# Second attention: the output bias in a TensorE product, the masked keys on ScalarE, the PSUM banks dealt out anew

## The edit

The output bias is no longer added to the residual by GpSimd (and no longer multiplied by the gate ahead of the loop): TensorE adds it to the output product, as identity times `bo1`, in the same PSUM accumulation. The masked keys are no longer made by one VectorE operation over 384 columns, but by four ScalarE operations of 96 columns, one a head, with the mask as scale and the masked bias as bias. The key product moves from bank 0 to bank 1 and the softmax sums from bank 1 to bank 0. VectorE's order changes: the statistics of x2 come first, then a wait for the sums, then x3, the reciprocal, and the statistics of x3.

```diff
@@ -166,6 +166,7 @@
         wo1 = sb("wo1", [P, D])
         bq1 = sb("bq1", [P, 1])
         bk1 = sb("bk1", [P, 1])
+        bk4 = sb("bk1_of_head", [P, GH])
         bv1 = sb("bv1", [P, 1])
         bv1b = sb("bv1_columns", [P, D])
         bo1 = sb("bo1", [P, D])
...
@@ -607,11 +608,6 @@
                     wait_free(pool, s["xq4_made"], b)
                     apart(pool)
                     g.tensor_scalar(n4, z4[t.ring(12, 4)], FP8_TOP, 0.0, ALU.mult, ALU.mult).then_inc(s["n4_made"], 1)
-                if (b := t.at(3)) is not None:
-
-                    pool.wait_ge(s["xn3_made"], b + 1)
-                    g.tensor_tensor(XR[:, bass.ds(b, 1), :].rearrange("q o d -> q (o d)"),
-                                    XR[:, bass.ds(b, 1), :].rearrange("q o d -> q (o d)"), bo1[:, :], ALU.add).then_inc(s["x2b_made"], 1)
                 if (b := t.at(0)) is not None:
                     gather(b, t.par(0), t.chunk)
                 if (b := t.at(15)) is not None:
...
@@ -750,6 +746,15 @@
                     wait_edge(act, t, s["num_mm"], b - 1)
                     A.activation(PT1[t.par(6)].rearrange("q (g w) -> q g w", g=NG), PS[:, 4:4 + NG, 0:TAIL], ACT.Exp,
                                  scale=DH1 ** -0.5).then_inc(s["exp1"], 1)
+                if (b := t.at(4)) is not None:
+                    if isinstance(b, int) and b == 0:
+                        for p in range(2):
+                            act.wait_ge(s[f"ys_stored{p}"], NCH * NG_B // 2 * 16)
+                    act.wait_ge(s["KT_mm"], b + 1)
+                    wait_edge(act, t, s["ST_mm"], b - 1)
+                    for h in range(GH):
+                        A.activation(KB1[t.par(4)][:, h * KW:(h + 1) * KW], PS[:, 1, 0:KW], ACT.Identity, bias=bk4[:, h:h + 1],
+                                     scale=mask4[:, h:h + 1]).then_inc(s["KB_made"], 1)
                 if (b := t.at(6)) is not None:
                     act.wait_ge(s["V1_mm"], b + 1)
                     wait_edge(act, t, s["mxT_mm"], t.seen(5, 1))
...
@@ -1021,7 +1026,7 @@
             link(V.tensor_scalar(bv1b[:, :], ident[:, :], 0.0, bv1[:, 0:1], ALU.mult, ALU.add), "kq_step")
             dve.wait_ge(s["bv_mm"], 1)
             link(V.tensor_tensor(bo1[:, :], bo1[:, :], PS[:, 3, 0:D], ALU.add), "kq_step")
-            link(V.tensor_scalar(bo1[:, :], bo1[:, :], tg[:, 1:2], None, ALU.mult), "kq_step")
+            link(V.tensor_scalar(bk4[:, :], mask4[:, :], bk1[:, 0:1], None, ALU.mult), "kq_step")
 
             link(V.reciprocal(scr[:, :], sc[:, :]), "kq_step")
             link(V.tensor_tensor(scm[:, :], sc[:, 0:1], sc[:, 1:2], ALU.mult), "kq_step")
...
@@ -1101,37 +1106,25 @@
                     p = t.par(1)
                     dve.wait_ge(s["u_made"], b + 1)
                     V.scalar_tensor_tensor(res(b), gy[1][p], WT[1][:, bass.ds(b, 1)], uc, ALU.mult, ALU.add).then_inc(s["x2_made"], 1)
-                wait_free(dve, s["KT_mm"], t.seen(4, 1))
+                if (b := t.at(1)) is not None:
+                    dve.wait_ge(s["x2_made"], b + 1)
+                    wait_edge(dve, t, s["agg3"], b)
+                    apart(dve)
+                    V.bn_stats(st3, res(b)).then_inc(s["stats3"], 1)
+                wait_free(dve, s["den_mm"], t.seen(7, 1))
                 if (b := t.at(8)) is not None:
                     wait_edge(dve, t, s["Y1_mm"], b + 1)
-                    wait_edge(dve, t, s["x2b_made"], b + 1)
                     V.scalar_tensor_tensor(res(b), PS[:, 0, D:2 * D], tg[:, 1:2], res(b), ALU.mult,
                                            ALU.add).then_inc(s["x3_made"], 1)
-                if (b := t.at(4)) is not None:
-                    if isinstance(b, int) and b == 0:
-                        for p in range(2):
-                            dve.wait_ge(s[f"ys_stored{p}"], NCH * NG_B // 2 * 16)
+                if (b := t.at(7)) is not None:
                     wait_edge(dve, t, s["Y1_mm"], t.seen(8, 1))
-                    wait_edge(dve, t, s["ST_mm"], b - 1)
-                    V.scalar_tensor_tensor(KB1[t.par(4)].rearrange("q (h k) -> q h k", h=GH),
-                                           PS[:, 0, 0:KW].rearrange("q (o k) -> q o k", o=1).to_broadcast([P, GH, KW]),
-                                           bk1[:, 0:1],
-                                           mask4[:, :].rearrange("q (h o) -> q h o", o=1).to_broadcast([P, GH, KW]),
-                                           ALU.add, ALU.mult).then_inc(s["KB_made"], 1)
+                    wait_free(dve, s["OT1_made"], b)
+                    V.reciprocal(rd1, PS[:, 0, 0:P]).then_inc(s["rd1_made"], 1)
                 if (b := t.at(8)) is not None:
                     dve.wait_ge(s["x3_made"], b + 1)
                     wait_edge(dve, t, s["agg4"], b)
                     apart(dve)
                     V.bn_stats(st4, res(b)).then_inc(s["stats4"], 1)
-                if (b := t.at(1)) is not None:
-                    dve.wait_ge(s["x2_made"], b + 1)
-                    wait_edge(dve, t, s["agg3"], b)
-                    apart(dve)
-                    V.bn_stats(st3, res(b)).then_inc(s["stats3"], 1)
-                if (b := t.at(7)) is not None:
-                    dve.wait_ge(s["den_mm"], b + 1)
-                    wait_free(dve, s["OT1_made"], b)
-                    V.reciprocal(rd1, PS[:, 1, 0:P]).then_inc(s["rd1_made"], 1)
                 if (b := t.at(1)) is not None:
                     dve.wait_ge(s["stats3"], b + 1)
                     wait_free(dve, s["xn3_made"], b - 1)
...
@@ -1356,7 +1349,8 @@
 
                 wait_free(pe, s["OT1_made"], t.seen(7))
                 wait_free(pe, s["mxT_cp"], t.seen(5))
-                for made, lag in (("x3_made", 8), ("KB_made", 4), ("rd1_made", 7), ("V1_cp", 6)):
+                wait_edge(pe, t, s["KB_made"], GH * t.seen(4))
+                for made, lag in (("x3_made", 8), ("rd1_made", 7), ("V1_cp", 6)):
                     wait_edge(pe, t, s[made], t.seen(lag))
                 if (b := t.at(5)) is not None:
                     for g in range(NG):
...
@@ -1376,10 +1370,11 @@
 
                 wait_free(pe, s["mx1_made"], 2 * t.seen(5, 1) - 1)
                 if (b := t.at(8)) is not None:
-                    mm(PS[:, 0, D:2 * D], OT1, wo1[:, :]).then_inc(s["Y1_mm"], 1)
+                    mm(PS[:, 0, D:2 * D], OT1, wo1[:, :], stop=False)
+                    mm(PS[:, 0, D:2 * D], ident[:, :], bo1[:, :], start=False).then_inc(s["Y1_mm"], 1)
                 if (b := t.at(4)) is not None:
                     pe.wait_ge(s["ctxc_loaded"], b * 16 + 16)
-                    mm(PS[:, 0, 0:KW], wk1[:, :], ctxc[t.ring(4, 4)][:, 0:KW]).then_inc(s["KT_mm"], 1)
+                    mm(PS[:, 1, 0:KW], wk1[:, :], ctxc[t.ring(4, 4)][:, 0:KW]).then_inc(s["KT_mm"], 1)
                 wait_free(pe, s["mx1_made"], 2 * t.seen(5, 1))
                 if (b := t.at(5)) is not None:
                     T.transpose(PS[:, 2, TAIL:], mx1, ident[:, :]).then_inc(s["mxT_mm"], 1)
...
@@ -1396,7 +1391,7 @@
                     wait_edge(pe, t, s["exp1"], b + 1)
                     for c in range(NKB):
                         for g in range(NG):
-                            last = mm(PS[strips[g], 1, 0:P], sum1[:, c * KEYS:(c + 1) * KEYS], pt[:, g, c * P:(c + 1) * P],
+                            last = mm(PS[strips[g], 0, 0:P], sum1[:, c * KEYS:(c + 1) * KEYS], pt[:, g, c * P:(c + 1) * P],
                                       start=(c == 0), stop=(c == NKB - 1))
                     last.then_inc(s["den_mm"], 1)
                     wait_edge(pe, t, s["V1_cp"], b + 1)
```

More of the change, by code:

```diff
@@ L294, in flamingo_two_layers @@
             xs_loaded0 xs_loaded1 xsT_mm xsT_cp h_mm h_made hT_mm hT_cp y_mm y_made ys_stored0 ys_stored1
-            gi_made gy_made0 gy_made1 ctxc_loaded c_consts u_made x2_made x2b_made stats3 agg3 varc_made rsc_made xn3_made xT3_mm xT3_cp
+            gi_made gy_made0 gy_made1 ctxc_loaded c_consts u_made x2_made stats3 agg3 varc_made rsc_made xn3_made xT3_mm xT3_cp
             QT_mm QT_cp KT_mm KB_made S1_mm mx1_made mxT_mm mxT_cp ST_mm exp1 V1_mm V1_cp den_mm rd1_made num_mm OT1_made
```

## The computation

```python
Q = query @ Wq + bq          # query: layer norm of x, 128 x 128 a sequence
K = key @ Wk + bk            # key and value: the context, 77 x 128
V = value @ Wv + bv
# 16 heads of 8 features each
scores = einsum('bhqd,bhkd->bhqk', Q, K) / sqrt(8)
attn = softmax(scores, axis=-1)
out = einsum('bhqk,bhkd->bhqd', attn, V)
x = x + tanh(g_xattn[1]) * (out.reshape(b, sq, 128) @ Wo + bo)
```

## Baseline

| | before |
|---|---|
| time, median of 3 | 1229.52 us (1228.74 to 1234.06) |
| the profiled execution: time, and span in the trace | 1234.55 us, 1232.7 us |
| busy share of the span | PE 88%, PEld 70%, DVE 67%, POOL 54%, ACT 48% |
| busy in 100 us of the last stage (900 to 1000) | PE 88.73, DVE 75.47, POOL 74.98, ACT 47.48 us |
| granted TensorE clock in that stretch, of full speed | 0.98 |

### One profiled run, no edit

How to read it: one execution, slowest core, us unless ns; L and a number is a source line. 1 busy time by engine, 2 the same in 40 slices (tenths; PEclk the granted TensorE clock), 3 DMA queues, 4 the chain that set the end, 5 groups by cost and what they waited for, 6 DMA issues and landing times. The chain is left out here.

```text
span 1232.7 us, 42219 instructions
## 1 busy us (share of the span) xinstructions
PE 1079.3 (88%) x13496; PEld 857.4 (70%) x13499; DVE 823.1 (67%) x2573; ACT 595.3 (48%) x1415; POOL 668.4 (54%) x1283
## 2 busy tenths in 40 slices
PE   5999999969999984988999968899989989898994
PEld 4777787747777762777877846767767666666672
DVE  1777777786777756444444446777878777677784
ACT  2666666636556641433444423344544444444454
POOL 2333333316777775766410025577777777676755
PEclk9999999979999985999999988999999999999997
DMA  3321213313433101334432321111111111111101
GB/s 73 86 49 37 54 35 79 83 33 91 111 87 94 43 25 54 114 115 120 118 95 85 96 67 30 33 31 37 37 41 42 37 38 37 38 37 38 37 27 30
DMA packets 106901, 74.34 MB, mean 60 GB/s; under 512 B 21361, under 2 KB 98289, under 8 KB 106737
## 3 DMA queue, kind: packets, MB, share of 16 engines
q1 hardware_dynamic: 98544, 55.40, 17.7%
q0 software_dynamic: 8192, 16.79, 4.7%
HBM read 38.60 MB, written 33.55 MB: 59 GB/s over the span
## 5 line engine op out<-in xcount | busy, mean ns | idle before, releaser
L662 ACT ACTIVATE arena<-PS 77x512 f32<-77x512 f32 (+4 forms) x736 | 304.6, 441 | 495.7 <-PE PS L1180 269.2
L1180 PE MATMUL PS<-arena 128*32 128x128 f32 (+5 forms) x9488 | 468.1, 292 | 58.0 <-issue 27.1
L1180 PEld LDWEIGHTS PS<-arena 128*32 128x32 f32 (+4 forms) x9488 | 356.2, 146 | 146.1 <-issue 60.5
L1180 PE MATMUL PS<-w,arena 128*128 x960 | 200.9, 326 | 7.2 <-issue 5.3
L601 POOL DMA_INDIRECT arena<-moe_results,arena x128 | 129.7, 1014 | 71.8 <-POOL arena L597 49.7
L521 POOL DMA_INDIRECT moe_rows<-arena x128 | 127.9, 999 | 71.7 <-POOL arena L517 48.8
L1180 PEld LDWEIGHTS PS<-w,arena 128*128 128x128 f32 x960 | 136.8, 197 | 27.5 <-issue 15.7
L536 POOL TENSOR_TENSOR arena<-arena,minus_half 128x2 f32<-128x2 f32 (+1 forms) x70 | 47.8, 683 | 189.7 <-DVE arena L837 168.6
L643 POOL TENSOR_TENSOR arena<-arena,minus_half 128x2 f32<-128x2 f32 (+1 forms) x71 | 51.4, 723 | 167.9 <-DVE arena L1159 162.8
L1060 DVE TENSOR_TENSOR arena<-PS,b_rows 128x256 f32<-128x256 f32 x160 | 67.8, 425 | 86.5 <-PE PS L1180 71.7
L1180 PEld LDWEIGHTS PS<-arena,wk_wq 128*128 128x128 f32 x512 | 80.6, 198 | 45.5 <-issue 43.0
(11 more groups left out here) (151 smaller groups left out, 1679.8 us busy)
## 6 DMA issues: line engine op xcount, KB each, us to landing
moe_rows<-zeros SPq DMA_DIRECT2D x64, 160.0 KB, 2.5
arena<-moe_rows SPq DMA_DIRECT2D x40, 256.0 KB
moe_results<-arena SPq DMA_DIRECT2D x40, 256.0 KB
residual<-in_x SPq DMA_DIRECT2D x64, 64.0 KB
w<-in_W SPq DMA_DIRECT2D x32, 128.0 KB
arena<-in_ctxC SPq DMA_DIRECT2D x64, 64.0 KB
out<-arena SPq DMA_DIRECT2D x64, 64.0 KB, 1.6
arena<-in_ctxT SPq DMA_DIRECT2D x32, 77.0 KB
```

What stands on the lines that cost most here:

```text
L662: A.activation(o, i, ACT.Copy).then_inc(s[done], 1)
L1180: return T.matmul(o, l, r, start=start, stop=stop)
```

## Expected

VectorE and TensorE were taken to bound each second-attention step in turn. VectorE's 0.55 us plus TensorE's 0.1 us made 0.65 us over some 60 steady steps, 39 us: 1268 us, with 1248 to 1286 us for 8 in 10.

## Measured

Slower: a run takes 2.6% more time than it did.

The changed kernel takes 1264.81 us (median; 1260.09 to 1272.52) against 1231.01 us for the kernel before, measured beside it (1228.14 to 1238.07). The ratio is 1.0263, with a 95% interval of 1.023 to 1.0295: some 34 us slower.

The account below looks back on a forecast made before the run.

Parts of the forecast that it names:

- The update behind the sums: VectorE, second attention: the residual update (0.35 us) now waits for the softmax sums, costing about 0.27 us a step.
- The statistics behind the reciprocal: VectorE, second attention: the residual's statistics (0.29 us) now follow the reciprocal, costing about 0.28 us a step.
- The two added TensorE passes: TensorE, ahead of the transpose of the maxima: about 0.25 us of issue, little room left, so 0.1 us may stay.
- ScalarE's four operations: ScalarE, before the value copy: at most 1.46 us meet 1.37 us of idle time, so they nearly fit.
- The way to the other side: Old banks hold TensorE's sums up; most of the 1.39 us wait goes, near 1191 us; 0.07 for over 0.5% faster.

## Review

### Why the prediction held, and where one term had the wrong sign

The forecast was 1268 us; the kernel takes 1264.81 us, a ratio of 1.0263 (1.023 to 1.0295).

The main cause is VectorE's new order. The residual update now waits for the softmax sums, because both lie in one PSUM bank, and the statistics of the residual come behind the reciprocal. With this part alone, keys and bias left where they were, the kernel took 1.0277 (1.0253 to 1.030) of the time before, as much as the whole change. That the two are so nearly equal is chance: moving the bias gave some back and moving the keys took some, as the points below show. Why such a small move costs so much: each step is a ring. VectorE works almost, if not quite, without a pause (0.22 us idle in 4.2 us) from the sums through reciprocal, head outputs and row maxima. TensorE needs the head outputs for the next scores and the maxima for the transpose behind them, and gives the next sums about 3 us after the maxima; in one step of the kernel before VectorE waited 1.39 of these 3 us. Work that fits into that wait is free; work behind the sums delays the head outputs, and TensorE with them: it waited for them for 29.1 us in 380 us, against 1.3 us before. The change took an operation of 0.61 us (the masked keys) out of the free part and moved two short ones from there into the paid part.

The Trainium skill, page "PSUM — Partial Sum Buffer", section "PSUM bank collisions raise a hardware error", says that two engines may not touch one bank in the same 32-partition quadrant at once, reads included. By that page ScalarE's read of the key product and VectorE's read of the output product need either an order or two banks, which fits the new deal of the banks; no run here shows a collision.

Point by point:

- The update behind the sums, forecast at 0.27 us a step: measured 0.27 us (a step of 7.54 us with the statistics alone moved, 7.81 us with both). Right by the steps; by the times the update adds only the difference between 1.0202 and 1.0277.
- The statistics behind the reciprocal, forecast at 0.28 us: the steady step rose from 7.23 to 7.54 us, 0.31 us. The kernel with that move alone took 1.0202 (1.0165 to 1.0239) of the time before. Right in kind, and at least as dear as forecast.
- The two added TensorE passes, forecast as a cost of 0.1 us: wrong in sign. With the bias alone moved to TensorE the kernel took 0.9943 (0.9909 to 0.9978) and the step fell by 0.20 us to 7.03 us. The step of the argument that failed was that passes ahead of the transpose push it back. They hardly did: the transpose came 2.85 us (median) after the scores began, against 2.78 us before, because TensorE had waited there for the maxima. Behind it, one of two unexplained pauses of TensorE in most steps was gone (48 such waits instead of 97 in 380 us), and with it the 0.65 us between the recorded end of the sums and their signal. Why the pause goes is open.
- ScalarE's four operations, forecast to nearly fit into its idle time: in the steady step they do (7.25 against 7.23 us with the keys alone moved). They take 1.41 us, and the value copy follows without a gap. But that leaves no reserve, and the step that put this term at nothing overlooked what lies outside the steady steps: with the keys alone moved the whole took 1.0108 (1.0063 to 1.0153), in part from seven steps of 7.7 to 9.3 us in which TensorE waited 1.0 to 2.2 us a step for ScalarE's queries. The changed kernel shows the same wait (1.75 us) at its second step: in the traced kernels with the keys on ScalarE the first two steps together take 16.5 to 16.8 us, in those without 13.7 to 14.5 us.
- The way to the other side, that the sums come late only because of the old banks: with banks and order alone changed, the time from the end of the maxima to the sums was 3.05 us, and 3.06 us before. Not so.

The steady steps add up: 0.27 + 0.31 - 0.20 = 0.38 us, and 7.61 - 7.23 = 0.38 us was measured. Between the first and the last reciprocal the two traced loops differ by 28.1 us: 20.5 us in the 54 steps in the middle, 2.9 us in the first two, 4.7 us in the last seven. The medians of the times differ by more than the traces, by 33.8 us, and where the rest lies was not seen. So the forecast of 39 us came near by some luck: 0.65 us a step was too much for 0.38 us, and no allowance outside the steady steps was too little. The parts do not add up by the ratios: 2.77% for the order, less 0.57% for the bias, leaves 2.20%, a little below the interval of the whole; with the 1.08% of the keys alone it is 3.28%, above it. Keys and bias together, with the old order, took 1.014, more than the two alone would give. What the keys cost thus depends on what else is moved, and their price inside the whole change was not measured by itself.

### What to carry to other kernels

Before moving an operation to relieve a busy engine, find which part of that engine's step follows the late input and which part fills the wait for it: here only the first part was paid. When an operand changes its PSUM bank, look at what its new neighbours make each other wait for; here a shared bank turned a free operation into one behind the latest event of the step. An engine filled to its last tenth of a microsecond may cost nothing in the steady step and still cost a per cent in stretches where the steps fall out of rhythm, so such a move should be timed by itself.

### What the runs showed of the hardware that was not expected

Two more 128x128 f32 passes on TensorE, in place of an addition on GpSimd, made each step 0.20 us shorter. In most steps the run of 72 short passes (f32, 128 x 32 weights) is broken by pauses that no semaphore explains, in single steps looked at of 0.22 and 0.34 us before and one of 0.32 us with the added passes. Why one goes is not settled; nothing was varied but the passes and the GpSimd addition that they replace (with VectorE's wait for it), and the two were not separated.

The records of TensorE do not show when its results are seen. In the kernel before, the last pass of the sums ends by the records at 1013.47 us, but VectorE is released at 1014.21 us only, behind the next pause; over 55 steps the median from that recorded end to the signal is 0.65 us, and 0.01 us in the kernel with the bias on TensorE. The Trainium skill, page "Perfetto Trace Analysis", section "Tensor Engine Instruction (MATMUL, LD_WEIGHTS)", says that the profiler estimates the end of such an instruction; the trace of the kernel before agrees, with these 0.65 us. When a product is done is better read from the start of the operation that waits for it.

Three times, eight steps apart, where the last stage's loop of four turns goes back to its head, a step takes 10.1 to 10.9 us in the kernel before and 10.7 to 11.3 us after, with one idle time of TensorE of 2.8 to 3.7 us that waits for nothing in the profile. Behind each the granted clock fell from 1.0 to 0.5 of full speed, for 3.4 us every time before. The first of them in the kernel before (PEclk is the granted clock):

```profile
core 0: us, PE busy (x) PEld busy (x) DVE busy (x) ACT busy (x) POOL busy (x), PEclk, DMA share, GB/s
993.70:997.10 3.40, 3.40 (x53) 3.08 (x56) 2.73 (x7) 0.00 (x0) 3.00 (x5) 0.50 0.17 48
```

Every traced kernel has these three steps (10.1 to 12.1 us). Beyond the steady step they add 10.0 us before and 9.9 us after, and are no part of the difference.
